# Expert outputs with tokens on partitions, the second mask on GpSimd, and sums of squares with the squares stationary

**Trace summary.** How to read it: one execution, slowest core, us unless ns; L and a number is a source line. 1 busy time by engine, 2 the same in 40 slices (tenths; PEclk the granted TensorE clock), 3 DMA queues, 4 the chain that set the end, 5 groups by cost and what they waited for, 6 DMA issues and landing times.

```text
span 141.3 us, 2813 instructions; the slowest of 8 cores (138.4 to 141.3 us)
## 1 busy us (share of the span) xinstructions
PE 121.5 (86%) x1064; PEld 89.3 (63%) x1068; DVE 93.2 (66%) x317; ACT 71.6 (51%) x218; POOL 21.0 (15%) x40
## 2 busy tenths in 40 slices
PE   6499879997998999998966999988997797996980
PEld 2182448864775699986833346555886695994950
DVE  3643996589925468928898998792679965423412
ACT  3030578537984799443332108574499998202010
POOL 3309100110001100002364310001100002020101
PEclk9999999999999999999999699999999999999999
DMA  4999999960000000000000000000000000000000
GB/s 117 219 259 268 373 307 309 294 162 5 0 0 5 0 0 0 5 0 0 0 2 0 0 5 0 0 0 5 0 0 2 0 7 0 0 5 0 19 0 19
DMA packets 2845, 8.43 MB, mean 60 GB/s; under 512 B 320, under 2 KB 1584, under 8 KB 2480
## 3 DMA queue, kind: packets, MB, share of 16 engines
q1 hardware_dynamic: 2832, 8.26, 20.5%
HBM read 7.73 MB, written 0.13 MB: 56 GB/s over the span
## 4 chain that ended last, share of the span: by engine, by line
PE 52%; DVE 18%; ACT 13%; issue 7%; POOL 5%; DMA 2%; POOLq 0%; DVEq 0%
ACT big L431 6%; PE banks L1039 5%; PE banks L884 4%; PE banks L953 4%; PE banks L943 4%; DVE big L626 3%; DVE top L625 3%; PE banks L915 3%; PE banks L1173 3%; PE banks L1146 3%; PE banks L1086 2%; PE banks L1110 2%; POOL rstd L315 2%; DMA first<-x_dram 2%; PE banks L969 2%
## 5 line engine op out<-in xcount | busy, mean ns | idle before, releaser
L315 POOL TENSOR_TENSOR rstd<-variance,powers 128x1 f32<-128x1 f32 x14 | 7.8, 556 | 87.6 <-DVE variance L583 85.4
L953 PE MATMUL banks<-first,big 128*128 128x128 f32 (+1 forms) x96 | 14.0, 280 | 2.1 <-ACT big L396 1.6
L403 ACT ACTIVATE big<-banks 128x512 f32<-128x512 f32 (+1 forms) x24 | 13.4, 601 | 2.5 <-PE banks L953 2.4
L953 PEld LDWEIGHTS banks<-first,big 128*128 128x128 f32 (+1 forms) x96 | 10.4, 140 | 6.6 <-ACT big L396 3.3
L625 DVE TENSOR_REDUCE top<-banks 128x4 f32<-128x512 f32 (+1 forms) x18 | 12.1, 672 | 3.3 <-PE banks L943 3.3
L626 DVE TENSOR_TENSOR big<-banks,top 128x512 f32<-128x512 f32 (+1 forms) x18 | 12.2, 680 | 0.6
L431 ACT ACTIVATE big<-banks,top 128x120 f32<-128x120 f32 x32 | 11.6, 468 | 0.0
L431 ACT ACTIVATION_READ_ACCUMULATOR big<-banks,top 128x1 f32 x32 | 9.5, 316 | 0.0
L396 ACT ACTIVATE big<-banks,top 128x128 f32<-128x128 f32 (+1 forms) x24 | 6.8, 372 | 5.0 <-DVE top L623 5.0
L884 PE MATMUL banks<-zeros 128*128 128x512 bf16 x25 | 7.9, 440 | 1.6 <-DVE variance L581 1.3
L1173 PE MATMUL banks<-big,weights 128*128 128x128 f32 x64 | 8.3, 283 | 0.8 <-DVE big L822 0.8
(11 more groups left out here) (215 smaller groups left out, 273.2 us busy)
## 6 DMA issues: line engine op xcount, KB each, us to landing
weights<-weights_dram SPq DMA_DIRECT2D x1, 1801.0 KB, 14.2
weights<-weights_dram SPq DMA_DIRECT2D x1, 1410.0 KB, 22.5
weights<-weights_dram SPq DMA_DIRECT2D x2, 512.0 KB, 16.8
weights<-weights_dram SPq DMA_DIRECT2D x1, 768.0 KB, 10.0
const<-c_dram SPq DMA_DIRECT2D x1, 512.0 KB, 15.5
weights<-weights_dram SPq DMA_DIRECT2D x1, 449.5 KB, 6.1
row_parts<-dense_part_ SPq DMA_DIRECT2D x3, 128.2 KB, 18.3
weights<-weights_dram SPq DMA_DIRECT2D x1, 259.0 KB, 15.7
```

What stands on the lines that cost most here:

```text
L315: pool.tensor_tensor(rstd[s][:, :], var[s][:, :], minus_half, ALU.pow).then_inc(ev[f"rstd{k}"][s], 1)
L403: act.activation(probs[s][0:keys, 4 * T * g:4 * T * g + 4 * T], b[s][g][0:keys, :], ACT.Exp, scale=scale)\
L953: last = pe.transpose(b[s][g][0:keys, T * j:T * j + T], shifted[s][:, at:at + keys], ident)
```

**Timings so far.**

| what | value |
|---|---|
| time, median of 3 runs | 143.15 us (142.54 to 143.21) |
| the profiled execution's own time | 143.15 us |
| span of its slowest core | 141.3 us (cores: 138.4 to 141.3) |
| granted TensorE clock, cores | 0.976 to 0.988 |
| TensorE busy | 121.5 us (86%) |
| VectorE busy | 93.2 us (66%) |
| ScalarE busy | 71.6 us (51%) |
| GpSimd busy | 21.0 us (15%) |
| busy from 60 to 70 us: TensorE, VectorE, ScalarE, GpSimd | 9.53, 6.47, 4.18, 2.02 us |
| busy from 70 to 80 us: TensorE, VectorE, ScalarE, GpSimd | 7.37, 8.91, 1.99, 5.02 us |

**Reference program.**

```python
def _time(space):
    return jnp.sqrt(jnp.clip(jnp.sum(space * space, -1, keepdims=True) + 1.0, EPS))

def _llinear(x, W, b):
    s = x @ W.T + b
    return jnp.concatenate([_time(s), s], axis=-1)

def _lmlp(x, W1, b1, W3, b3, W2, b2):
    s = jax.nn.silu(_llinear(x, W1, b1)[..., 1:]) * _llinear(x, W3, b3)[..., 1:]
    h = jnp.concatenate([_time(s), s], axis=-1)
    return _llinear(h, W2, b2)

def _lresnet(x, y, w):
    z = x + w * y
    inner = -z[..., :1] ** 2 + jnp.sum(z[..., 1:] ** 2, -1, keepdims=True)
    return z / jnp.sqrt(jnp.clip(-inner, EPS))

# y starts at (1, 0, ..., 0); each token steps through its two experts in the order of their
# numbers, then through the shared expert with weight 1
y = _lresnet(y, _lmlp(xt, expert), weight)       # twice
out = _lresnet(y, _lmlp(xt, shared), 1.0)
```

**Modification.** Each mask's masked values become the stationary operand and the second weights the moving one, so that an expert output arrives with tokens on partitions, in a bank of its own. The transposes and the copies ahead of them go. The second mask is copied from PSUM to SBUF by ScalarE as bf16 and multiplied on GpSimd. For the sums of squares, each chunk of squares is stationary and two selector columns move. The first expert's square and the shared expert's square go to ScalarE, and the scalars of the first step are computed before the second expert's output is there. The lists of orders are new. Three of the four warm matmuls ahead of slot 1's last output go too.

```diff
-CONST32 = [..., ("pair", 96)]
+CONST32 = [..., ("pair", 3)]
-KEEP_WARM = {..., "step0": (3, 5), "step1": (1, 5), "step2": (1, 2), "x4": (1, 3), ..., "f.out": (1, 4)}
+KEEP_WARM = {..., 'step0': (3, 5), 'step1': (1, 5), 'step2': (1, 2), 'x4': (1, 3), ..., 'f.out': (1, 1)}
...
 # GpSimd
+                def keep_last():
+                    pool.wait_ge(ev["mask_last"][s], nth(n, "mask_last"))
+                    pool.wait_ge(ev["hidden"][s], nth(n, "hidden", 1))
+                    pool.tensor_tensor(kept[s][:, 1024:2048], hid[s], mask_last[s][:, :], ALU.mult)\
+                        .then_inc(ev["kept_last"][s], 1)
-                    "e.out": lambda: time("otime_in", "otime", slice(6, 9), slice(9, 12)),
+                    "e.out0": lambda: time("otime_in", "otime", slice(6, 8), slice(9, 11)),
+                    "e.out1": lambda: time("last_in", "last_time", slice(8, 9), slice(11, 12)),
...
 # ScalarE
+                def last_mask_out():
+                    act.wait_ge(ev["spread"][s], nth(n, "spread", 0))
+                    act.activation(mask_last[s][:, :], banks[s][:, 0:1024], ACT.Copy).then_inc(ev["mask_last"][s], 1)
-                def sums_out():
-                    act.activation(sumsT[s], b[s][0][:, 0:128], ACT.Copy).then_inc(ev["sumsT"][s], 1)
-                def outputs_out():
-                    act.activation(outsT[s], b[s][1][:, 0:2 * D], ACT.Copy).then_inc(ev["outsT"][s], 1)
+                def square_of(name, place, at, done):
+                    act.wait_ge(ev[name][s], nth(n, name))
+                    act.activation((z, junk)[place][s][:, :], oe[s][:, D * place:D * place + D], ACT.Square,
+                                   accum_out=sm[s][:, at:at + 1]).then_inc(ev[done][s], 1)
+                def scale_last():
+                    act.wait_ge(ev["placed"][s], nth(n, "placed"))
+                    act.activation(yy[s][:, :], oe[s][:, 2 * D:3 * D], ACT.Copy, scale=sm[s][:, 27:28])\
+                        .then_inc(ev["scaled"][s], 1)
...
 # VectorE
-                def keep(j):
-                    dve.tensor_tensor(kept[s][:, 1024 * j:1024 * j + 1024], banks[s][:, 1024 * j:1024 * j + 1024], hid[s], ALU.mult)\
+                def keep():
+                    dve.tensor_tensor(kept[s][:, 0:1024], banks[s][:, 0:1024], hid[s], ALU.mult)\
                         .then_inc(ev["kept"][s], 1)
-                def outputs():
-                    dve.wait_ge(ev["experts"][s], nth(n, "experts"))
-                    link(dve.tensor_tensor(oe[s][:, 0:2 * D], b[s][1][:, 2 * D:4 * D], tw[s], ALU.add))
-                    square_of(0)
-                    square_of(1).then_inc(ev["otime_in"][s], 1)
-                    ... (three cross products, then length_one's scalars after the wait for otime)
+                def first_output():
+                    add_time_part(0)
+                    dve.wait_ge(ev["oe"][s], nth(n, "oe", 0))
+                    link(cross(0, 1, 37))
+                def last_output():
+                    add_time_part(1)
+                    dve.wait_ge(ev["oe"][s], nth(n, "oe", 1))
+                    dve.tensor_tensor_reduce(out=yy[s][:, :], in0=oe[s][:, 2 * D:3 * D], in1=oe[s][:, 2 * D:3 * D],
+                                             scale=1.0, scalar=0.0, op0=ALU.mult, op1=ALU.add,
+                                             accum_out=sm[s][:, 8:9]).then_inc(ev["last_in"][s], 1)
+                    link(cross(0, 2, 36))
+                    cross(1, 2, 38)
+                    link(dve.tensor_scalar(w1x12, x12, w1, None, ALU.mult))
                 def length_two():
                     dve.wait_ge(ev["rescale"][s], nth(n, "rescale", 0))
-                    dve.scalar_tensor_tensor(sm[s][:, 35:36], r1, c2, one_w2w2, ALU.mult, ALU.add)\
-                        .then_inc(ev["inner"][s], 1)
-                    ...
+                    dve.tensor_scalar(w2r1_twice, r1, w2_twice, None, ALU.mult)
+                    dve.wait_ge(ev["last_time"][s], nth(n, "last_time"))
+                    link(dve.tensor_scalar(c2, t2, w1t1_one, w1x12, ALU.mult, ALU.subtract))
+                    link(dve.scalar_tensor_tensor(c2, c2, 0.0, w2r1_twice, ALU.max, ALU.mult))
+                    dve.tensor_scalar(sm[s][:, 35:36], c2, one_w2w2, None, ALU.add).then_inc(ev["inner"][s], 1)
+                    dve.tensor_copy(oe[s][:, 2 * D:2 * D + 1], t2).then_inc(ev["placed"][s], 1)
+                    ...
...
 # TensorE
                 def norms():
                     pe.wait_ge(ev["square"][s], nth(n, "square"))
-                    for u in range(2):
-                        for j in range(4):
-                            pe.matmul(b[s][0][32 * j:32 * j + 32, 0:128], k32("pair")[:, 32 * u:32 * u + 32],
-                                      squares[s][:, 128 * (2 * j + u):128 * (2 * j + u) + 128],
-                                      start=(u == 0), stop=(u == 1 and j > 0))
-                    pe.matmul(b[s][0][0:32, 0:128], k32("pair")[:, 64:96], sh[s][:, 256:384], start=False, stop=True)
+                    for c in range(8):
+                        pe.matmul(b[s][2][:, 2 * c:2 * c + 2], squares[s][:, 128 * c:128 * c + 128], k32("pair")[:, 0:2],
+                                  start=True, stop=True)
+                    pe.matmul(b[s][2][:, NE:NE + 1], sh[s][:, 256:384], k32("pair")[:, 2:3], start=True, stop=True)
-                def flip_sums():
-                    pe.transpose(b[s][0][:, 0:128], sumsT[s], ident).then_inc(ev["norms"][s], 1)
                 def outputs(j):
-                    for c in range(4 * j, 4 * j + 4):
-                        pe.matmul(to.rearrange("p (j t) -> p j t", j=2), w(2, "w2")[:, 128 * c:128 * c + 128], chunks[:, :, c, :],
-                                  start=(c == 0), stop=False)
+                    pe.wait_ge(ev["kept"][s], nth(n, "kept"))
                     if j == 1:
+                        pe.wait_ge(ev["kept_last"][s], nth(n, "kept_last"))
+                    to = b[s][3 - 2 * j][:, 0:D]
+                    pe.matmul(to, mT[s][:, :], row("e" + "AB"[j]), start=True, stop=False)
+                    for c in range(8):
+                        last = pe.matmul(to, kept[s][:, 1024 * j + 128 * c:1024 * j + 128 * c + 128],
+                                         w(2, "w2")[:, 128 * c:128 * c + 128], start=False, stop=(c == 7))
+                    last.then_inc(ev["outs"][s], 1)
-                def flip_outputs():
-                    for i in range(2):
-                        last = pe.transpose(b[s][1][:, 256 + D * i:256 + D * i + D], outsT[s][:, D * i:D * i + D], ident)
-                    last.then_inc(ev["experts"][s], 1)
-                    "e.flip": flip_masks, "e.A": lambda: spread(0), "e.B": lambda: spread(1),
-                    "e.norms": norms, "e.outA": lambda: outputs(0), "e.nflip": flip_sums,
-                    "e.outB": lambda: outputs(1), "e.oflip": flip_outputs,
+                    "e.h3b": lambda: hidden("w3", "b3", 3, "h3"), "e.B": lambda: spread(1), "e.A": lambda: spread(0),
+                    "e.norms": norms, "e.outA": lambda: outputs(0), "e.sides": sides, "e.outB": lambda: outputs(1),
```

More of the change, by code:

```diff
@@ L81 @@
 SIGNALS = {
-    "pool": ["rstd0", "rstd1", "rstd2", "time", "otime", "rescale", "rescale", "rescale", "rstd4", "rstd5", "rstd6", "base", "rstd7"],
+    "pool": ["rstd0", "rstd1", "rstd2", "kept_last", "time", "otime", "rescale", "last_time", "rescale", "rescale", "rstd4", "rstd5", "rstd6", "base", "rstd7"],
     "act": ["xT0", *attention(0, "q", "v", *HEADS_DONE["act"]), "v1", "oT0", "lks", "lks",
             "xT1", *attention(1, "q", *HEADS_DONE["act"], "oT"), "mlp_act", "lvs", "lvs",
-            "xT2", "gexp", "shared_silu", "silu", "silu", "maskT", "square", "sumsT", "outsT", "time_part",
+            "xT2", "gexp", "shared_silu", "silu", "silu", "maskT", "mask_last", "square", "time_part", "squared", "otime_in", "scaled",
             "xT4", "gate_exp", *attention(2, "q", "v", *HEADS_DONE["act"], "oT"),
@@ L89 @@
             "var1", "xn1", *attention(1, *HEADS_DONE["dve"], "onorm"),
-            "var2", "xn2", "top", "masks", "shared", "hidden", "hidden", "kept", "kept", "time_in", "otime_in",
-            "inner", "inner", "inner", "var4", "xn4", "kx2", "key_gate", *attention(2, *HEADS_DONE["dve"], "onorm"),
+            "var2", "xn2", "top", "masks", "shared", "hidden", "hidden", "kept", "time_in", "shared_oe", "oe", "inner", "oe", "last_in", "inner", "placed", "inner", "var4", "xn4", "kx2", "key_gate", *attention(2, *HEADS_DONE["dve"], "onorm"),
             "var5", "xn5", *attention(3, "topped", "topped", "share", "topped", "share", "topped", "turned", "share", "turned", "share"), "var6", "xn6", "fchosen", "fT", "var7", "out_ready"],
@@ L94 @@
            "xflip1", "qkv1", *attention(1, *HEADS_DONE["pe"], "oflip", "oflip"), "mlp", "ymlp", "lv", "lv",
-           "xflip2", "gate", "h1", "h1", "h3", "h3", "mflip", "spread", "spread", "sums", "norms", "outs", "experts",
```

(111 more changed lines are left out.)

38 lines of the change are left out of this document (15 added, 23 removed).

**Outcome.** Run time went up by 3.6%.

The changed kernel takes 147.79 us (median of 4 runs, 147.65 to 148.54) against 143.06 us before: 3.6% slower, ratio 1.0358 with a 95% interval of 1.0321 to 1.0395. The forecast was 139.6 us.

The account below looks back on a forecast made before the run. TensorE was taken to bound the kernel until about 71.7 us, then a chain of small operations. Some 4.5 us less there, minus 1 us for the sums, left 3.5 us: 139.6 us, 137.2 to 142.2 with 8 in 10.

Parts of the forecast that it names:

- The sum of the forecast: Whole kernel: some 4.5 us less in slot 1's tail, 1 us more for the sums, leaving 3.5 us.
- VectorE as relieved: VectorE in each slot: it loses a wide multiply and two squares; no separate time given.
- the low clock only in the tail: After slot 1's last expert matmul: a shorter gap may spare part of the low clock; five warm matmuls took 2.32 us.
- The rival: Expert stage: GpSimd's second mask, about 2.3 us, starves TensorE 2 us per slot, giving 144.5 us; chance of slower 0.09.
- The sums: Sums of squares on TensorE: 9 full f32 blocks loaded in two passes, 0.5 us more per slot, 1 us together.
- The tail: Slot 1's last expert matmul to its next transposition: 12.5 us falls to about 8, some 4.5 us less.
- slot 1's first step: In the tail: the change moves the first step ahead of the second expert's output; no separate size.
- the three or four forecast: Powers following the output in the tail: three or four of about 600 ns, instead of one of 857 and three of 608.
- a gain of 3.5 us: Behind the expert stage: the next attention passes on perhaps all of the 3.5 us left.
- The output matmuls cost the same: TensorE's expert outputs: twice as many matmuls with half of the columns, at the same cost.

**Why the prediction was wrong.**

The forecast was 139.6 us, 3.5 us less than before; the kernel went from 143.06 to 147.79 us. A core's two batch elements are called slot 0 and slot 1.

**The main cause, and the step that failed: the multiply on GpSimd stops small VectorE copies.** The sum of the forecast had no term for moving the second mask's multiply to GpSimd; it even counted VectorE as relieved, and named the move only as an unlikely way to a slower end. It cost 4.2 us. The multiply of 128x1024 takes 2.13 us, close to the 2.3 us forecast from GpSimd's 1158 ns for 513 columns. TensorE never waited for its product. What it did was to hold up VectorE: a cast of two columns took 2.15 instead of 0.17 us and a copy of two columns 2.04 instead of 0.16 us, each ending with the multiply. Both stand ahead of the multiply by the first mask, for which TensorE then idled 0.6 and 1.9 us. With the multiply on VectorE, and the rest of the change in place, the copies took 0.17 and 0.16 us and the kernel 143.56 us: this one step is worth 4.2 of the 4.7 us. With the multiply cut to 64 columns on GpSimd (0.31 us, the cast 0.32 us) it took 143.96 us. The Trainium skill's page "SBUF — State Buffer", section "Who interferes with whom", says that GpSimd shares a pair of ports with VectorE, that copies and casts can take this pair, and that whoever comes second blocks until the first has finished; by that rule the copies end when the multiply does, and the trace agrees (57.14 against 57.12 us).

**The clock more than doubled the price.** Of the output matmuls behind the two waits, 16 instructions took 3.4 and 3.5 us instead of 2.0 us on the slowest core, at a granted clock of 0.75 (60 to 64 us) and 0.57 (72 to 76 us), so partly at 1.2 instead of 2.4 GHz. Behind the first wait three of the eight cores fell, among them the two longest (146.0 and 145.9 us); behind the second all eight did. With warm matmuls (matmuls on zeros) filling the waits, and the stall left in, the clock stayed up and the time fell to 144.98 us: 2.8 us of the loss came by this road. The two prices overlap and don't add. The forecast looked for the low clock only in the tail, where it expected to win some back, and not in a new wait ahead of the dense matmuls.

**The rival named the right place and the wrong road.** The way to a slower end was said to be the second mask starving TensorE, at 2 us of idle in each slot and slow VectorE beside it, 144.5 us. The starving came, but through the first mask's product on VectorE, at 0.6 and 1.9 us of idle. Its price was too low, with no term for the clock.

**The sums were mis-sized.** The forecast gave the new sums of squares 0.5 us more in each slot. They take 2.1 us (56.32 to 58.44 us) where the old ones took 0.8 (60.08 to 60.92 us), so 1.3 us more, and their real price is not that time: with the old form put back, the transposition of the sums left out, the kernel gained 1.25 us with the mask on VectorE, although slot 1's wait for VectorE only grew in its place. With the mask on VectorE, slot 1's first outputs behind the new sums and 0.2 us of idle took 3.56 us on the slowest core and at least 2.99 on all eight, and behind the old sums and 1.50 us of idle 2.00 us on all eight. What the low clock there costs shows with two warm matmuls in that idle stretch: from slot 0's transposition ahead of the experts to slot 1's behind them, the five cores that kept the clock took 37.5 us and the three that lost it 38.6. So about 1.0 us of the 1.25 is the clock. With the mask on GpSimd the old form gained as much by the median, to 146.54 us, but from runs that spread over 2.2 us.

**The tail was right in kind and too large in size.** From slot 1's last output to the transposition for the next attention it was said to shrink from 12.5 to about 8 us; it shrank to 10.0 us. VectorE was busy for 2.87 and 3.65 us of the two 4 us stretches from 76 to 84 us, and slot 0's closing steps stand ahead of slot 1's there: the chain of waits runs through them from 77.89 to 78.98 us. Nor did slot 1's first step come ahead of its last output, which ends at 77.90 us: the power that it needs runs from 78.03 to 78.80 us and the step begins at 78.90 us. So five of slot 1's powers on GpSimd follow the output (0.77, 0.55, 0.55, 0.55 and 0.59 us, 3.0 us together), not the three or four forecast.

**The stage gave back little even without the stall, and the next attention kept 1.0 us.** The forecast let the next attention pass on perhaps all of a gain of 3.5 us. From slot 0's transposition ahead of the experts to slot 1's behind them, the kernel before took 37.7 us and the changed one 42.4 us on its slowest core. With warm matmuls in the waits it took 39.4 us, and with the multiply on VectorE and two warm matmuls, on the five cores that kept their clock, 37.5 us: with neither stall nor low clock the stage gained 0.2 us, since the stretch ahead of slot 1's last output lost nearly what the tail gained. Behind slot 1's transposition the changed kernel takes 58.2 to 58.3 us to its end on each of the eight cores, and the kernel before 57.2 to 57.3. That 1.0 us lies in the next attention, ahead of the transposition of slot 0's attention output, which comes 10.0 instead of 9.0 us later; it is there in every version with the new order. The slots enter that attention 7.0 us apart instead of 9.1; whether this is the reason, no run shows.

**What held.** The output matmuls cost the same in TensorE time at full clock: 2.00 us for 16 instructions of 128 columns, against 1.9 to 2.0 us for 8 of 256. With the mask on VectorE and the old sums, the transposition of the sums still left out, the rest of the change is a small gain, 142.30 against 143.2 us, ratio 0.9934 (0.9917 to 0.995). It did not come the way that was forecast: on the slowest core of each profile the expert stage begins 1.35 us earlier (45.08 instead of 46.43 us), ahead of all that the forecast reckoned with. The lists of orders are new there too, but no run shows the cause.

**Open.** The three warm matmuls taken out ahead of slot 1's last output, and the new order by itself, were not run alone. What lowers the clock on some cores and not on others, with the same instructions, is not shown either: two warm matmuls in the version with the mask on VectorE kept it up on five cores only, and the time of the slowest core did not fall (143.76 us).

**What to carry to other kernels.**

Before work is moved to an idle GpSimd, look at what VectorE runs beside it: it is not GpSimd's own time that has to fit, but every small copy or cast of VectorE that can fall into it and what stands behind that copy. A matmul with the data stationary and only a few columns moving replaces transposes at a price in time and, ahead of dense matmuls, in clock; price it with the clock of what follows. On several cores a repair counts only if it holds on all of them: the slowest sets the time.

**What the runs showed of the hardware.**

- A two-column copy or cast on VectorE that starts within a GpSimd multiply ends with it: 0.17 us became 2.15 us beside 2.14 us, and 0.32 us beside 0.31 us. Within the second multiply a one-column tensor_scalar that began 0.05 us after the multiply was not slowed (L774 at 66.78 us, 0.15 us).
- The f32 matmuls with 128x128 stationary and 2 columns moving follow each other at 0.11 us an instruction (16 from 56.32 to 58.08 us), as do those with 128 columns moving (16 from 65.49 to 67.33 us): fewer moving columns made an instruction hardly shorter.
- TensorE's granted clock fell on all eight cores behind 2 us of such sums and 0.2 us of idle (slot 1's outputs 2.99 to 3.56 us), stayed up on all eight behind such sums with no idle (slot 0's outputs, 2.00 us) and behind short sums and 1.50 us of idle, and fell on four of eight behind short sums and 3.2 us of idle. The same instructions on the same chip split between cores, so one core's trace is no proof that a stretch keeps its clock.
